# Zero fills split and moved, the strip rows of keys and queries in another order, and transposes moved across the router's logits

## What was changed

The diff has four parts.

1. **Zero fills.** `vbd` is no longer filled on POOL; ACT fills it with one Copy of 4096 elements, the first item of its list. `kbd` is filled in 8 pieces of 512 elements and `pos` in 2. `own_head` moves ahead of `shift`. Two new semaphores are raised early, `ident_set` after `ident`, `heads_set` after `own_head`; the first transposes wait for the first, `angles_table` for the second, and `gains_table` takes over the wait for `consts`. SyncE waits for the fills before the first load of `kbd`.
2. **Strip rows.** In DRAM the part c now stands between the value d and the 128 rows, and the order of a tile's 32 partitions becomes (value, part) in place of (part, value). One DMA now loads all 32 partitions of a tile: 4 loads of `qs` and 4 of `kbd` for a chunk in place of 8 and 8.
3. **Transposes of the next chunk.** On TensorE they move from the head of a stage to the end of the stage before, between the transposes of the second norm's rows and the logits; the logits get a wait for `probabilities` of the following chunk.
4. **ScalarE's order.** The copy of the second norm's transposed rows goes ahead of the root `amplitudes(b)`, and the copy of the next chunk's transposed rows stands behind it, ahead of the exponential of the sigmoid.

```diff
--- before.py
+++ after.py
@@ -107,8 +107,8 @@
         return nc.dram_tensor(name, shape, F32, kind="Internal").ap()
 
     v_d = dram("v_rows", [T, E])
-    k_d = dram("k_strips", [NCHUNK, S, 2, HEADS, D, P])
-    q_d = dram("q_strips", [NCHUNK, S, 2, 2, HEADS, D, P])
+    k_d = dram("k_strips", [NCHUNK, S, HEADS, D, 2, P])
+    q_d = dram("q_strips", [NCHUNK, S, 2, HEADS, D, 2, P])
     y_d = dram("y_rows", [NCHUNK, NQ, HEADS, D, P // S])
     slots_d = [dram(f"slot_rows{h}", [SLOTS, E]) for h in range(HALVES)]
 
@@ -275,9 +275,9 @@
         wsum = sb("wsum", [P, S])
         wr = sb("wr", [P, S])
 
-        (x0_in, x_in, small_in, w_in, gw_in, zeroed, upper_set, tick_set, biased, map0_ready, gains_tabled,
+        (x0_in, x_in, small_in, w_in, gw_in, ident_set, heads_set, zeroed, upper_set, tick_set, biased, map0_ready, gains_tabled,
          maps_tabled) = (sem(n) for n in (
-             "x0_in", "x_in", "small_in", "w_in", "gw_in", "zeroed", "upper_set", "tick_set", "biased", "map0_ready",
+             "x0_in", "x_in", "small_in", "w_in", "gw_in", "ident_set", "heads_set", "zeroed", "upper_set", "tick_set", "biased", "map0_ready",
              "gains_tabled", "maps_tabled"))
         slots_blank = [sem(f"slots_blank{h}") for h in range(HALVES)]
         v_stored, v_loaded = sem("v_stored"), sem("v_loaded")
@@ -378,8 +378,8 @@
                 def put(dst, src, done):
                     sp.dma_start(dst, src[:, :].rearrange("p (s n) -> p s n", s=S)).then_inc(done, 16)
 
-                kv = kc.rearrange("a s c h d n -> (a c) (h d) s n")
-                qv = qc.rearrange("a s c v h d n -> (a c) v (h d) s n")
+                kv = kc.rearrange("a s h d c n -> (a c) (h d) s n")
+                qv = qc.rearrange("a s v h d c n -> (a c) v (h d) s n")
                 sp.wait_ge(state_ready["q"], f * 6 + 6)
                 put(qv[0, 0], fin["q", "x"], q_stored)
                 put(qv[1, 0], fin["q", "y"], q_stored)
@@ -392,18 +392,16 @@
                 sp.wait_ge(q_stored, f * 64 + 64)
                 if has_before(f):
                     sp.wait_ge(pat_ps, f)
-                qb = qc.rearrange("a s c v h d n -> (a s) c d (v h) n")
+                qb = qc.rearrange("a s v h d c n -> (a s) (d c) (v h) n")
                 for s in range(S):
-                    for a in range(2):
-                        r = 32 * s + 16 * a
-                        sp.dma_start(qs[r:r + 16, :, :, :].rearrange("p v h n -> p (v h) n"), qb[s, a])\
-                            .then_inc(q_loaded, 16)
+                    sp.dma_start(qs[32 * s:32 * s + 32, :, :, :].rearrange("p v h n -> p (v h) n"), qb[s])\
+                        .then_inc(q_loaded, 16)
                 sp.wait_ge(k_stored, f * 32 + 32)
-                kb = kc.rearrange("a s c h d n -> (a s) c d h n")
+                kb = kc.rearrange("a s h d c n -> (a s) (d c) h n")
+                if not has_before(f):
+                    sp.wait_ge(zeroed, 2)
                 for s in range(S):
-                    for a in range(2):
-                        r = 32 * s + 16 * a
-                        sp.dma_start(kbd[r:r + 16, s, :, :], kb[s, a]).then_inc(k_loaded, 16)
+                    sp.dma_start(kbd[32 * s:32 * s + 32, s, :, :], kb[s]).then_inc(k_loaded, 16)
 
             def measured(b):
 
@@ -455,14 +453,16 @@
             c.link(g.memset(ident[:, :], 0.0))
             c.link(g.affine_select(out=ident[:, :], in_=ident[:, :], compare_op=ALU.not_equal, fill=1.0,
                                    base=0, pattern=[[-1, P]], channel_multiplier=1))
+            g.memset(tick[:, 2:3], 0.0).then_inc(ident_set, 1)
+
+            c.link(g.memset(own_head[:, :], 1.0))
+            c.link(g.affine_select(out=own_head[:, :], in_=own_head[:, :], compare_op=ALU.is_gt, fill=0.0,
+                                   base=(HEADS - 1) * D, pattern=[[0, 1]], channel_multiplier=-1))
+            g.memset(tick[:, 3:4], 0.0).then_inc(heads_set, 1)
 
             c.link(g.memset(shift[:, :], 0.0))
             c.link(g.affine_select(out=shift[:, :], in_=shift[:, :], compare_op=ALU.not_equal, fill=1.0,
                                    base=-D, pattern=[[-1, P]], channel_multiplier=1))
-
-            c.link(g.memset(own_head[:, :], 1.0))
-            c.link(g.affine_select(out=own_head[:, :], in_=own_head[:, :], compare_op=ALU.is_gt, fill=0.0,
-                                   base=(HEADS - 1) * D, pattern=[[0, 1]], channel_multiplier=-1))
 
             c.link(g.affine_select(out=stay[:, :], in_=ident[:, :], compare_op=ALU.is_ge, fill=0.0,
                                    base=-(HEADS - 1) * D, pattern=[[0, P]], channel_multiplier=1))
@@ -493,10 +493,13 @@
             c.link(g.memset(eps[:, 1:2], 1e-12))
             g.memset(score[:, :, :], 0.0)
             g.memset(choice[:, :, :, :], 0.0).then_inc(consts, 1)
-            g.memset(vbd[:, :, :, :], 0.0).then_inc(zeroed, 1)
-            g.memset(kbd[:, :, :, :], 0.0).then_inc(zeroed, 1)
-            g.memset(pos[:, :, :], 0.0).then_inc(zeroed, 1)
-            pool.wait_ge(zeroed, 3)
+            for s in range(S):
+                for h in range(0, HEADS, HEADS // 2):
+                    ins = g.memset(kbd[:, s, h:h + HEADS // 2, :], 0.0)
+            ins.then_inc(zeroed, 1)
+            for n in range(0, TILES, TILES // 2):
+                k = c.step(g.memset(pos[:, n:n + TILES // 2, :], 0.0))
+            c.after(k)
 
             def blank_slots(n):
                 h, a = n // BLANKS, n % BLANKS
@@ -822,7 +825,7 @@
 
             def angles_table():
 
-                dve.wait_ge(consts, 1)
+                dve.wait_ge(heads_set, 1)
                 dve.wait_ge(small_in, 16 * 6)
 
 
@@ -850,6 +853,7 @@
 
             def gains_table():
 
+                dve.wait_ge(consts, 1)
                 dve.wait_ge(sines, 1)
                 sin, cos = sc[:, 0, :], sc[:, 1, :]
                 c.link(v.tensor_tensor(gain[:, :, 0], cos[:, A_HALF:A_HALF + 3], sin[:, A_HALF:A_HALF + 3], ALU.add))
@@ -1102,7 +1106,6 @@
                 a_.activation(sh_act[n % 2][0:NI, :], bank[2][0:NI, :], ACT.Silu).then_inc(sh_silu, 1)
 
             def stages(f, b=None, w=None):
-                transposed(f, xnT, bank[2], xT_ps, xT_ready)
                 if w is not None:
                     magnitudes(w, 0)
                     magnitudes(w, 1)
@@ -1123,12 +1126,18 @@
                 if w is not None:
                     deviation(w, rt2, stdb, var2, std2)
                 negative(f)
-                amplitudes(b)
                 if w is not None:
                     transposed(w, xn2T, bank[6], xn2T_ps, xn2T_ready)
+                amplitudes(b)
+                if f + 1 < NCHUNK:
+                    transposed(f + 1, xnT, bank[2], xT_ps, xT_ready)
+                if w is not None:
                     sigmoid(w)
 
 
+            act.wait_ge(tick_set, 1)
+            a_.activation(vbd[:, :, :, :].rearrange("p n t d -> p (n t d)"), tick[:, 0:1].to_broadcast([P, NP * 8 * D]),
+                          ACT.Copy).then_inc(zeroed, 1)
             deviation(0, rt, std, var1, std1)
             transposed(0, xnT, bank[2], xT_ps, xT_ready)
             act.wait_ge(sup_exp, 1)
@@ -1142,6 +1151,7 @@
             deviation(1, rt, std, var1, std1)
             state_squares(0, 2)
             negative(0)
+            transposed(1, xnT, bank[2], xT_ps, xT_ready)
             stages(f=1, b=0)
             for j in range(NCHUNK - 2):
                 stages(f=j + 2, b=j + 1, w=j)
@@ -1182,7 +1192,7 @@
             def transpose_x(n, bk, src, ready, ps):
 
                 if not has_before(n) and src is xn:
-                    pe.wait_ge(consts, 1)
+                    pe.wait_ge(ident_set, 1)
                 pe.wait_ge(ready, n * S + S)
                 if src is xn and has_before(n):
                     pe.wait_ge(state_ready["q"], n * 6)
@@ -1234,8 +1244,8 @@
             def pattern(b, half):
 
                 if half == 0:
-                    pe.wait_ge(k_loaded, b * 128 + 128)
-                    pe.wait_ge(q_loaded, b * 128 + 128)
+                    pe.wait_ge(k_loaded, b * 64 + 64)
+                    pe.wait_ge(q_loaded, b * 64 + 64)
                     if has_before(b):
                         pe.wait_ge(amp_ready, b * 4 - 3)
                 for n in range(half * P // 2, (half + 1) * P // 2):
@@ -1320,6 +1330,8 @@
                 if not has_before(r):
                     pe.wait_ge(gw_in, 16 * 2)
                 pe.wait_ge(xn2T_ready, r + 1)
+                if r + 1 < NCHUNK:
+                    pe.wait_ge(pr_ready, (r + 2) * 4)
                 for s in range(S):
                     ins = t.matmul(bank[1][:, s * NE:(s + 1) * NE], xn2T[:, (r * S + s) * P:(r * S + s + 1) * P], gwt[:, :],
                                    start=True, stop=True)
@@ -1379,7 +1391,6 @@
                 ins.then_inc(sh_down_ps, 1)
 
             def stages(f, b=None, w=None):
-                transpose_x(f, bank[2], xn, xn_ready, xT_ps)
```

(4 more changed lines are left out.)

## The program it belongs to

```python
x = x + attention(layernorm(x))     # over the 8 heads of one position, not over positions
x = x + experts(layernorm(x))
```

## Where the time went without the edit

| | |
|---|---|
| median of three runs | 604.84 us |
| the profiled execution's own time | 604.58 us |
| its span (first to last instruction) | 602.8 us |
| granted TensorE clock, mean over the span | 0.808 |
| PE, DVE, ACT, POOL busy | 434.3, 378.2, 222.5, 332.6 us |
| DMA | 96.20 MB, mean 160 GB/s |

### Profiler output for the unedited kernel

The page is one execution under the profiler, slowest core; times in us unless marked ns, Lnnn a source line. Parts: engine busy times, 40 slices in busy tenths (PEclk is TensorE's granted clock), DMA queues, the critical chain, the costliest instruction groups (busy, mean ns, idle before and its releaser), DMA issues. The chain is left out here.

```text
span 602.8 us, 11643 instructions
## 1 busy us (share of the span) xinstructions
PE 434.3 (72%) x3624; PEld 351.0 (58%) x3625; DVE 378.2 (63%) x1311; ACT 222.5 (37%) x415; POOL 332.6 (55%) x405
## 2 busy tenths in 40 slices
PE   3286199859977975958946349999999999994000
PEld 1132184546556444826533239999999999994000
DVE  6888415593859986455878505998456666665222
ACT  2422024314443432033522016666666666661000
POOL 8273054205601330047777647777777777777775
PEclk9679558956986897578977559999999999997555
DMA  7268937946892249059655155777777777754212
GB/s 168 39 230 263 108 93 301 163 49 238 215 187 44 43 100 122 2 85 230 212 141 157 48 178 174 232 232 224 224 233 234 224 229 226 228 164 147 68 53 74
DMA packets 108511, 96.20 MB, mean 160 GB/s; under 512 B 34994, under 2 KB 83378, under 8 KB 108466
## 3 DMA queue, kind: packets, MB, share of 16 engines
q1 hardware_dynamic: 95666, 62.09, 43.7%
q0 software_dynamic: 12800, 33.57, 16.5%
HBM read 44.25 MB, written 51.38 MB: 159 GB/s over the span
## 5 line engine op out<-in xcount | busy, mean ns | idle before, releaser
L97 POOL DMA_INDIRECT slot_rows<-xn,rows x128 | 124.7, 974 | 88.9 <-DVE rows L800 41.6
L1545 POOL DMA_INDIRECT back<-slot_rows,rows x128 | 124.1, 970 | 39.0 <-issue 31.7
L1663 PE MATMUL bank<-wall,slot_xT 128*128 x512 | 88.8, 317 | 0.0
L520 POOL TENSOR_TENSOR tick<-tick 128x1 f32<-128x1 f32 x24 | 7.1, 296 | 134.2 <-ACT wall L1050 97.2
L1663 PEld LDWEIGHTS bank<-wall,slot_xT 128*128 128x128 f32 x512 | 78.1, 193 | 0.3 <-issue 0.3
L1243 PE MATMUL bank<-qs,kbd 128*32 128x16 f32 x1024 | 47.5, 251 | 36.5 <-DMA kbd<-k_strips 36.5
L1683 PE MATMUL bank<-wall,hidT 88*128 x512 | 68.7, 278 | 1.4 <-DVE slot_y L1598 1.4
L1243 PEld LDWEIGHTS bank<-qs,kbd 128*32 128x32 f32 x1024 | 46.8, 207 | 38.9 <-DMA kbd<-k_strips 37.9
L1591 DVE TENSOR_TENSOR hid<-gate,bank 128x176 f32<-128x176 f32 x128 | 41.5, 334 | 43.9 <-ACT gate L1564 43.6
L1598 DVE COPY slot_y<-bank 128x512 f32<-128x512 f32 x64 | 44.3, 692 | 34.1 <-PE bank L1683 32.1
L1683 PEld LDWEIGHTS bank<-wall,hidT 88*128 88x128 f32 x512 | 63.0, 194 | 1.9 <-issue 1.9
(11 more groups left out here) (238 smaller groups left out, 720.5 us busy)
## 6 DMA issues: line engine op xcount, KB each, us to landing
slot_rows<-pos POOLq DMA_DIRECT2D x32, 512.0 KB, 5.3
slot_x<-slot_rows SPq DMA_DIRECT2D x64, 256.0 KB
slot_rows<-slot_y SPq DMA_DIRECT2D x64, 256.0 KB
wall<-in_wpack SPq DMA_DIRECT2D x22, 256.0 KB
q_strips<-wall SPq DMA_DIRECT2D x16, 256.0 KB, 3.2
qs<-q_strips SPq DMA_DIRECT2D x32, 128.0 KB, 5.9
k_strips<-wall SPq DMA_DIRECT2D x8, 256.0 KB, 3.7
kbd<-k_strips SPq DMA_DIRECT2D x32, 64.0 KB, 8.0
```

Source lines behind the costliest of these rows:

```text
L97: g.indirect_dma_start(out=slots_d[h][:, :], out_offset=at_k, in_=xn2[:, i, :], in_offset=None)\
L1545: nc.gpsimd.indirect_dma_start(out=back[:, m % BACK, :], out_offset=None, in_=slots_d[h][:, :], in_offset=at_k).then_inc(back_in[m % BACK ...
L1663: ins = t.matmul(bank[2 + 2 * (r4 % 2) + n // 2][:, n % 2 * 2 * NI:(n % 2 + 1) * 2 * NI], slot_xT[:, r4 % 2, n * P:(n + 1) * P], up_cols[: ...
```

## Measured

The kernel now needs 2.9% less time.

The changed kernel takes 588.08 us (median of 4 runs, 582.67 to 590.75); the kernel before took 604.24 (median of 4), measured beside it. The ratio is 0.971, its 95% interval [0.967, 0.975]; the gain is 16.2 us. The forecast was 580.8, a gain of 24.0; the time lies inside its range and outside the own range of case A (575 to 587). The profiled execution took 586.86 us, its span is 585.1, its clock 0.823.

The account below looks back on a forecast made before the run. Bound: the scatter's start at 262.41, set by the stages before it, plus an unchanged tail. Set-up 4.8, chunks 6.1, 5.1, 1.9 and 6.1 sum to 24.0 us: 604.84 to 580.8 us, range 573 to 598.

Parts of the forecast that it names:

- case A: Whole kernel: all terms arrive as summed, 580.8 us, own range 575 to 587; chance 0.63.
- The rate of the loads: Strip loads of each chunk: 32 partitions per DMA raise 112 GB/s to 200, saving 6.1 us a chunk.
- Case B: Strip loads: their rate doesn't change, only set-up, reorder and some issue time are gained, 597.5 us; chance 0.14.
- case D: Strip stores: writing every second 512 bytes slows them from 289 to 112 GB/s, kernel slower, 615 us; chance 0.04.
- Set-up: Before chunk 0: `angles_table` starts earlier, so the projection's bias ends earlier; 4.8 us taken, between 3.2 and 5.7.
- The slow case: Set-up: DVE stands still during POOL's ten pieces until about 14.5, table ends at 17.1, 3.2 us gained.
- Chunk 0: PE's first wait for `kbd`, 16.93 us: the faster load takes 6.1 us off it.
- Chunk 1: PE's wait of 7.50 us: 6.1 fits, less 1.0 for POOL's `gain_t` running beside DVE, 5.1 us gained.
- case C: Loads come early but DVE takes gain back in chunks 1 and 3, set-up gives 3.2: 587.5 us; chance 0.13.
- C's sign of being wrong: Forecast counts as wrong if the patterns' idle time is gone while the scatter start, 262.41, moved by less than 18.
- Chunk 2: Stage bound by DVE: earlier load brings nothing; the reorder starts DVE's list 1.9 us earlier (0 to 2.5).
- Chunk 3: PE's wait of 7.18 us and DVE's 8.07 us before `places(0)`: 6.1 us fits into both.

Follow-up runs that it names:

- experiment 1: Only the new strip rows, with 8 loads for a chunk, put on the kernel before: 597.91 us, ratio 0.990.
- experiment 5: Changed kernel with the 11 slot zero-fill DMAs that POOL issued in stage (2,1,0) moved to other stages: 580.61 us, ratio 0.961.
- experiment 9: On experiment 5, ScalarE's fill of `vbd` moved from the head of its list to behind the negation of chunk 0: 579.75 us, ratio 0.958.
- experiment 10: Kernel before with the new strip rows and the slot zero fills moved out of stage (2,1,0), nothing else: 589.30 us, ratio 0.974.
- experiment 12: Experiment 5 together with the changes of experiment 7 and experiment 9: 577.45 us, ratio 0.954.
- experiment 7: On experiment 5, strip loads on two queues: SyncE loads partitions 0 to 63, ScalarE's queue 64 to 127: 579.76 us, ratio 0.961.
- experiment 8: On experiment 5, strip loads on two queues, mixed: SyncE loads tiles 0 and 2, ScalarE's queue 1 and 3: 582.81 us, ratio 0.965.
- experiment 2: Only the set-up change (zero fills split and moved, early semaphores, `own_head` moved) put on the kernel before: 598.19 us, ratio 0.992.
- experiment 11: On experiment 5, DVE's choice of groups and experts moved behind the logits' scaling and the state products: 579.89 us, ratio 0.959.
- experiment 3: Only the moved transposes and ScalarE's new order, with the logits' new wait, put on the kernel before: 602.77 us, ratio 0.998.
- experiment 4: The changed kernel again, unaltered, on the same chip as its parts timed alone: 588.98 us, ratio 0.973 to the kernel before.
- experiment 6: Kernel before with only the slot zero-fill DMAs moved out of stage (2,1,0): 602.52 us, ratio 0.999.

## Review

### Why the prediction was right in direction and 7 us short

**What bounds the kernel.** Right. The time from the scatter to the end is unchanged within 0.8 us (339.6 to 340.4), and it is 339.0 to 340.1 in the profiles of experiments 1, 5, 9, 10 and 12; what the scatter gains the kernel gains.

**The rate of the loads.** Right in kind; the size was 183 to 198 GB/s in place of 200. From store to pattern the four chunks took 21.30, 20.93, 20.37 and 21.17 us before, and 15.69, 16.44, 16.04 and 16.30 after: 4.3 to 5.6 saved in place of 6.1. By the Trainium skill ("SBUF — State Buffer", "Door 1: The DMA port swizzle") it would have been 189 GB/s and 5.7; the trace agrees with its rate. By the same section of the Trainium skill a port belongs either to partitions below 64 or to partitions from 64 on. Experiments 7 and 8 agree in order: two queues on different halves are the faster. They don't in size: twice the ports gave 209, not twice 185. Case B and case D are out; the stores' rate is 287 GB/s (289).

**Set-up.** 5.2 us at the bias (22.28 to 17.12) against 4.8. Both halves of that were off in opposite directions. DVE did get in between POOL's pieces: its operations beside them take 0.15 to 0.61 us in place of one of 7.78. That agrees with the rule of the Trainium skill ("SBUF — State Buffer", "SBUF: two separate sides") of an exclusive lock held for one instruction. So the table ended (at 15.0) before PE's product (11.41 + 5.12 = 16.5 by its row). But the root was late by 1.65 us, just over the 0.3 to 1.6 that I gave it: with the Copy first there is a table load ahead of it and another ahead of the root. Experiment 9 shows both: 1.38 us of bias. By the stores of chunk 0, 1.2 us were lost again, since the first entangling products ran at the lower clock (two products of L1237 in 2.05 us at 30.79, against 1.10 at 35.95 before, there L1227). The new set-up doesn't force that: in experiments 2, 5, 7 and 11, which have it too, the same two take 1.10 us. What decides it isn't shown.

Two sums of the prediction were off without effect. The slow case, DVE stopped until 14.5, gives by the earlier trace rows 14.5 + 3.2 = 17.7 for the table in place of 17.1, and 2.6 gained in place of 3.2. And loads at 224 GB/s with the faster set-up are 3 x 0.9 + 0.9 = 3.6 us better than case A, not 2.8.

**Chunk 0.** 7.5 against 6.1. The load gave 5.6; the other 1.9 came behind the pattern, where PE's first entangling products ran at full clock after a wait of 11.32 us in place of 16.93 (two products of L1237 in 1.02 us, before 1.92 for those of L1227). That the shorter wait is the reason was not tested by itself; no term of the sum had it.

**Chunk 1: the step that failed.** "Wait 7.50, so 6.1 fits" was worked out from PE and DVE alone, less 1.0 for POOL beside DVE: 5.1. The term measured 1.0. The load itself gave 4.5 (20.93 to 16.44); the other 3.5 went in the round trip of `y` through DRAM, which the sum didn't have: I had looked at what is late next on DVE, and not at the DMA queues. `y`'s round trip took 5.7 us from store issue to load issue in place of 3.7, and PE waited 4.19 us (8.77 in another execution) in place of 0.51.

POOL's fills (11 of 512 KB, 5.8 MB) moved along with the stage: the two batches are issued 15.7 and 16.6 us earlier, the store of `y` 16.6. What changed is the order of issues, by a microsecond or two. The six profiles with the fills in stage (2,1,0) fall into two groups (us):

| profile | v's store, from batch 1 | `yin` load, from batch 1 | `yin` load, from batch 2 | `yin` load to product | wait for `yin` |
|---|---|---|---|---|---|
| before | 5.9 ahead | 10.5 behind | 1.5 ahead | 3.9 | 0.51 |
| experiment 2 | 5.4 ahead | 10.5 behind | 1.4 ahead | 3.8 | 0.52 |
| experiment 3 | 5.7 ahead | 10.5 behind | 1.5 ahead | 4.0 | 0.55 |
| after | 3.4 behind | 11.5 behind | 0.4 behind | 6.1 | 4.19 |
| experiment 4 | 2.2 behind | 11.5 behind | 0.8 behind | 9.9 | 8.77 |
| experiment 1 | 1.0 behind | 11.5 behind | 1.1 behind | 9.7 | 8.85 |

With part 2 the store of v stands behind the first batch, `yin`'s load is issued 1.0 us later from that batch and falls behind the second one, and it takes 2 to 6 us more. That the fills are needed for the long wait is shown by experiments 5, 6 and 10: the same move of the fills brings 0.8 us before the change, 8.4 after it, and 10.3 beside the strips alone (5.5 to 15.8). That it is the place in front of the second batch that counts, and that v's store costs the 1.0 us, is read from this table and was not tested by itself. With the fills moved the whole change stands at 580.61 us.

Behind the wait the lower clock costs another 2.0 us: from the `yin` product to the stores of chunk 2 it takes 9.21 us, and 7.20 in experiment 5. Against the kernel before this doesn't show at the stores, since there they took 9.20 for another reason: SyncE's 16 issues for `vbd`, 12.60 us among the fills, ended at 164.61, and the stores went out at 164.65. It shows behind them, by ScalarE's root.

The term's 1.0 for POOL beside DVE has no counterpart at this wait, which PE reached the full 16.1 us earlier. From the pattern to the pattern square of chunk 1 DVE took 16.65 us in place of 14.53 (14.90 in experiment 5, 17.44 in 12), but that is not on the way to `yin`; whether POOL is the reason isn't settled.

This is not case C, though the time is C's within 0.6 us (588.08 and 587.5) and C's sign of being wrong came true: the waits at the patterns have shrunk, and the scatter moved by 16.9, less than 18. C let DVE take the gain back; here a DMA did. That the time lies in the range is luck in this part: the range held C and B, not this mechanism.

**Chunk 2.** The reorder was to bring 1.9 us in the stage that DVE bounds. From ScalarE's root to the pattern square of chunk 2 it took 33.7 us before and 32.1 after: 1.6. The direction and the bound are right; PE then waits for DVE:

```profile
189.97 0.52 PE L1265 MATMUL bank<-ident,pt 128*128 128x128 f32 x2 [3.73 <-DVE pt L657]
```

The term is -1.1 all the same. The lower clock of chunk 1 falls behind the stores (from them to the root 5.1 us in place of 3.0, 2.1 lost), and from the pattern square to the stores of chunk 3 it takes 19.7 us in place of 19.1: 1.6 less 2.1 less 0.6. In experiment 3, alone, it is worth 0.6 in the median, within the noise. In experiment 11 the stores of chunk 3 came 6.6 us earlier and the scatter 1.6, with no difference in the median: whoever forecasts a gain there must follow it to the scatter.

**Chunk 3.** 5.5 against 6.1: the load gave 4.9 (21.17 to 16.30), and 0.7 came between the pattern and the scatter. DVE's count comes at 239.42, and waits 2.37 us in place of the earlier trace rows 8.07.

**What the parts sum to.** 11.3 us one by one, 14.4 together. A part of the 3.1 us may be that alone the strips run their full collision (8.85 us of wait), while in the whole change it is now 4.19, now 8.77 long; but the intervals leave room for no difference at all.

### What to carry to other kernels

When a transfer is made faster, move every later step of that stage by the gain on paper, its small round trips through DRAM too, and look what bulk DMA stands at the place where they land. The bulk DMA may move along with them, as here, and a microsecond or two still turns their order round; the wait that grew began 27 us behind the pattern whose load became faster, and was for another transfer. Here it paid to keep bulk fills out of the stage in which TensorE waits for a small transfer, and where they stand is to be chosen again after each change of timing. Time gained in one stage, as in experiment 11, can be lost again before the end when the same engine's work adds up to the same.

### What of the hardware I had not expected

- A ScalarE Copy as the first activation costs a table load of 1.28 us, and the root behind it another; with the root first (experiment 9) there is one ahead of the root, and the Copy at 45.41 has none of its own.
- A load of one DMA (`yin`) among fills of 512 KB from GpSimd's queue: PE waited 0.51 us for it at 257 GB/s of traffic (before, 147.8 to 155.4) and 8.77 at 315 GB/s (experiment 4, 131.8 to 147.6), each time with the DMA engines over 0.8 busy; in the first case it was issued ahead of the second batch of fills, in the other behind it. In experiment 5, without the fills, the traffic was 91 GB/s (130 to 137), with no wait.
- Two queues that write the two halves of the partitions at once (0 to 63 and 64 to 127) make 209 GB/s, two that write tiles of the same half at once make 187, one makes 185.
- After 4.19 us of waiting for `yin` TensorE was granted 0.50 for the next 5 us (143 to 148), which made two 512-column products 1.92 us in place of 1.02; with no wait it stayed at 1.00.
